# A two-branch transformer layer on one core: where the expert weights are converted during the dense units, and how the last hidden group is split

## The chip, the cores and the metric

One Trainium2 chip, one of its cores. The metric is the device time of one launch in microseconds. Engines are named as the profile names them: TensorE (PE; its weight loads PEld), VectorE (DVE), ScalarE (ACT), GpSimd (POOL) and SyncE (SP), which only issues DMAs here.

## The reference, cut to what matters

4,096 tokens of 256 values pass a layer norm, then two branches, whose outputs are added to the input.

```python
xn = _layernorm(x)
x = x + attn(xn, ...) + ffn(xn, ...)
# attn: gated linear attention, then x2 = attn_out + xn, and a dense MLP of 704 hidden values
n = _rms(x2, mlp_norm_w)
mlp = silu(n @ W_gate) * (n @ W_up) @ W_down
# ffn: 8 experts, each token to its best two
xn_ = rms_norm(xn, norm_scale); scores = xn_ @ w_router.T
_, ids = top_k(scores, 2); c = softmax(scores)[ids]
h = val * silu(gate);  y = h @ w_down[e].T;  out = sum(yk * c) + xn
```

The part around the change is the MLP with gate and up projections (256 to 2 x 704), silu(gate) * up, and the down projection (704 to 256), first with the dense weights for all tokens, then with the weights of 8 experts for 8,192 token-expert pairs.

## The kernel before, in words

**Two phases.** Phase 1 (body) runs the norm, attention and router over 32 tiles of 128 tokens, to about 285 us. Phase 2 (step) runs the MLPs over units. A unit is two tiles (256 rows); NU = 56 units: DU = 16 dense units (rows of the attention output, in order), PU = 31 sparse units of two tiles of one expert, and 9 sparse units of one tile. Steps 0 to 3 are interleaved with the last tiles of phase 1 and with the routing (places, slots, probabilities, regions: long rows of small VectorE instructions).

**One step.** Step i holds three units at once. TensorE (step, L1436 on): transposes of unit i (L1448, four of them into bank 0); up projection of unit i-1 in three groups n = 0, 1, 2 (helper three, L1281 to L1283: a product is hi*hi + hi*lo + lo*hi in fp16); down projection of unit i-2 (L1490 on, with L1496 and L1497). Groups 0 and 1 are two chunks of gate columns (bank gb) and two of up columns (bank vb), 24 matmuls; group 2 is mixed, since 704 = 5.5 x 128: gate chunk 4, then chunk GCOL[5], which holds the last 64 gate and the last 64 up columns, both in gb, and up chunk 4 in vb, 18 matmuls. The banks of a group alternate, so group n waits for hid of group n-2 (groups2). ScalarE: yo of unit i-3 (L791), xT_h of unit i (L796), for each group sg = Silu (L806; L808 to L810 for the mixed one), and hT_h, the high half of hid (high, L779). VectorE: xT_l (L1179), for each group hid (L1190; L1193 and L1196 for the mixed one), and hT_l, the low half (low, L1170; L1173 and L1174 for group 2, whose last 64 values move to other partitions). high and low of group n-1 stand behind group n's sg and hid; those of group 2 stand in the next step behind group 0. POOL: usc and ysc, scale columns per unit (L591, L619, L622), the add of y to the output by an accumulating DMA (L625; L628 for sparse units), gathers for sparse units (L594), and from step 4 to 14 six scatters a step of token number and weight (meta, L638), which SP loads back in one piece (L451) when all have landed. The first gather, for unit 16, needs that load.

**Expert weights on the side.** wall holds nine weights as fp16 high and low halves. While the dense units run, experts 1 to 8 are loaded in fp32 into two staging buffers (weights(e), L366 to L375: up 1,408 KB, down 768 KB), their maxima taken (amax_up L859 to L863, amax_dn L867), spread to all partitions by TensorE (spread, L1378), turned to scales (scale_up, scale_dn), the high halves written by ScalarE (hi_up L679, hi_dn L684 and L686) and the low halves by VectorE (lo_up L897, lo_dn L901 and L906). Experts 1 and 2 follow a schedule of their own (steps 0 to 4). For expert e from 3: in the odd step 2e-1 amax_up behind group 0, scale_up and amax_dn behind group 2, spread_up at the end of the up projection, hi_up (both halves) at the end; in the even step 2e spread_dn behind group 0, scale_dn and lo_up, hi_dn behind group 1, lo_dn behind group 2. SP's queue is in order: dense(r) loads the rows of unit r (L413) after the transposes of unit r-2, and weights(r/2+1), behind every even r, waits for lo_up and lo_dn of the expert that used the buffer before.

## Time and profile before

| | us |
|---|---|
| median of 3 runs | 971.5 |
| lowest and highest | 970.17, 978.72 |
| the profiled execution, its own time | 970.87 |
| its span in the trace | 969.0 |
| TensorE, matmuls busy | 859.4 |
| VectorE, ScalarE, POOL busy | 628.3, 540.1, 509.8 |

The span is 1.9 us shorter than the time of the execution. Busy time of matmuls counts overlapping matmuls once. Times in the trace are us from the span's start. The stages: phase 1 to about 285 us, dense units to 520, sparse units of two tiles to about 864, then those of one tile.

### The profile page before, as it was taken

What the parts mean: (1) busy time and instruction counts of PE and PEld (TensorE: products, weight loads), DVE (VectorE), ACT (ScalarE), POOL (GpSimd) and SP (SyncE); (2) the same over time, 40 slices, a digit from 0 to 9 for tenths busy, and PEclk for the clock granted to TensorE, in tenths of its full rate; (3) what the DMA queues carried; (4) which work ended last, traced back from release to release, by engine and by line L of the source; (5) the groups of instructions that cost most, each with busy time, mean ns of one, the idle gap of its engine ahead of it and who ended that gap; (6) DMA issues with size and microseconds to landing.
All of it is one profiled execution on the core that took longest, in us unless ns stands there. A gap on an engine that the chain in (4) does not pass through costs nothing.

```text
span 969.0 us, 27564 instructions
## 1 busy us (share of the span) xinstructions
PE 859.4 (89%) x8679; PEld 711.2 (73%) x8680; DVE 628.3 (65%) x1600; ACT 540.1 (56%) x1194; POOL 509.8 (53%) x676
## 2 busy tenths in 40 slices
PE   1779989989966778999879999999999999999995
PEld 1456667667645666888768888888888888888773
DVE  5799989989967788788886444444444444443331
ACT  1567767778745356566665545455445554544442
POOL 4357767767621046577634455555555555545332
PEclk9899999999978989999999999999999999999999
DMA  9341222215101339988942222322222222222110
GB/s 127 78 144 61 78 68 70 82 66 179 61 32 60 90 38 132 126 132 131 132 42 51 51 46 47 47 45 42 43 43 47 48 47 43 48 40 40 20 20 1
DMA packets 64129, 65.40 MB, mean 67 GB/s; under 512 B 18736, under 2 KB 59216, under 8 KB 64048
## 3 DMA queue, kind: packets, MB, share of 16 engines
q1 hardware_dynamic: 43152, 41.54, 20.4%
q0 software_dynamic: 20192, 22.05, 15.0%
q8 instruction: 44, 0.72, 0.3%
q10 hardware_dynamic: 704, 0.79, 0.3%
q14 instruction: 37, 0.30, 0.1%
HBM read 38.91 MB, written 26.35 MB: 67 GB/s over the span
## 4 chain that ended last, share of the span: by engine, by line
PE 51%; issue 18%; POOL 11%; DVE 7%; DMA 6%; ACT 3%; SPq 1%; POOLq 0%; DVEq 0%; ACTq 0%
PE bank L1281 16%; PE bank L1283 15%; PE bank L1282 15%; DMA xg<-rows 5%; POOL rhp L511 3%; PE bank L1448 2%; POOL qbd L542 2%; POOL og L521 2%; POOL xs L537 2%; DVE pm L859 2%; PE bank L1497 1%; PE bank L1496 1%; POOL b_sb L527 1%; DVE hid L1190 1%; ACT wall L679 1%
## 5 line engine op out<-in xcount | busy, mean ns | idle before, releaser
L1281 PE MATMUL bank<-xT_h,wall 128*128 128x256 f16 (+1 forms) x1232 | 329.9, 268 | 14.6 <-DVE hid L1190 12.6
L1283 PE MATMUL bank<-xT_h,wall 128*128 128x256 f16 (+1 forms) x1232 | 329.7, 268 | 0.0
L1282 PE MATMUL bank<-xT_l,wall 128*128 128x256 f16 (+1 forms) x1232 | 328.3, 267 | 0.0
L1281 PEld LDWEIGHTS bank<-xT_h,wall 128*128 (+1 forms) x1232 | 121.5, 99 | 35.6 <-DVE hid L1190 13.4
L1190 DVE SCALAR_TENSOR_TENSOR hid<-bank,usc,sg 128x512 f32<-128x512 f32 (+1 forms) x112 | 79.2, 707 | 98.5 <-PE bank L1283 94.6
L1281 PE MATMUL bank<-wall,hT_h 128*128 (+1 forms) x515 | 140.5, 273 | 1.8 <-DVE hT_h L1174 1.6
L1282 PE MATMUL bank<-wall,hT_h 128*128 (+1 forms) x515 | 140.5, 273 | 0.0
L1283 PE MATMUL bank<-wall,hT_l 128*128 (+1 forms) x515 | 140.4, 273 | 0.0
L1283 PEld LDWEIGHTS bank<-xT_h,wall 128*128 (+1 forms) x1232 | 121.5, 99 | 15.4
L1282 PEld LDWEIGHTS bank<-xT_l,wall 128*128 (+1 forms) x1232 | 122.0, 99 | 13.0
L628 POOL DMA_INDIRECT out_x<-yo,ids x71 | 114.2, 1608 | 28.8 <-issue 25.8
L806 ACT ACTIVATE sg<-bank,usc 128x512 f32<-128x512 f32 (+1 forms) x112 | 73.1, 654 | 91.5 <-PE bank L1283 86.7
L1179 DVE SCALAR_TENSOR_TENSOR xT_l<-bank,xT_h 128x512 f16<-128x512 f32 (+1 forms) x56 | 36.3, 649 | 127.2 <-ACT xT_h L796 127.0
L591 POOL COPY usc<-ext 128x2 f32 (+1 forms) x56 | 22.3, 399 | 170.3 <-DVE hid L1196 170.1
L779 ACT ACTIVATE hT_h<-hid 128x512 f16<-128x512 f32 (+1 forms) x168 | 99.2, 591 | 16.9 <-DVE hid L1190 13.1
L791 ACT ACTIVATE yo<-bank,ysc 128x256 f32<-128x256 f32 x103 | 43.5, 468 | 90.8 <-PE bank L1497 90.8
L638 POOL DMA_INDIRECT meta<-pairs,slot_i x64 | 72.4, 1130 | 28.6 <-issue 19.2
L594 POOL DMA_INDIRECT xg<-rows,idg x71 | 72.7, 1024 | 23.9 <-issue 23.9
L1170 DVE TENSOR_TENSOR hT_l<-hid,hT_h 128x512 f16<-128x512 f32 (+1 forms) x112 | 71.6, 639 | 0.0
L1193 DVE SCALAR_TENSOR_TENSOR hid<-bank,usc,sg 64x256 f32<-64x256 f32 (+1 forms) x56 | 26.3, 469 | 59.0 <-ACT sg L810 57.9
L808 ACT ACTIVATE sg<-bank,usc 64x256 f32<-64x256 f32 (+1 forms) x56 | 25.2, 451 | 68.5 <-PE bank L1283 68.3
L511 POOL TENSOR_TENSOR rhp<-rh,half 128x4 f32<-128x4 f32 x32 | 32.6, 1020 | 51.1 <-DVE rh L927 51.0
(248 smaller groups left out, 2005.0 us busy)
## 6 DMA issues: line engine op xcount, KB each, us to landing
stage_u<-in_wup SPq DMA_DIRECT2D x9, 1408.0 KB, 10.0
stage_d<-in_wdn SPq DMA_DIRECT2D x9, 512.0 KB
xin<-in_x SPq DMA_DIRECT2D x32, 128.0 KB, 2.2
rows<-xr SPq DMA_DIRECT2D x32, 128.0 KB, 1.9
rows<-n_sb SPq DMA_DIRECT2D x32, 128.0 KB, 1.7
out_x<-b_sb SPq DMA_DIRECT2D x32, 128.0 KB, 1.7
xg<-rows SPq DMA_DIRECT2D x16, 256.0 KB
out_x<-yo POOLq DMA_DIRECT2D x16, 256.0 KB, 17.5
```

The lines of the kernel that those rows point to most:

```text
L511: g.tensor_tensor(rhp[:], rh[:], half[:], ALU.pow).then_inc(sem("rhp_ready"), 1)
L594: g.indirect_dma_start(out=xg[:, x_.q, a, :], out_offset=None, in_=rows, in_offset=bass.IndirectOffsetOnAxis(ap=idg[:, x_.q, a:a + 1], axi ...
L628: g.indirect_dma_start(out=out, out_offset=bass.IndirectOffsetOnAxis(ap=ids[:, w.q, a:a + 1], axis=0), in_=yo[:, w.q, a, :], in_offset=Non ...
L638: g.indirect_dma_start(out=meta, out_offset=bass.IndirectOffsetOnAxis(ap=slot_i[:, m_, k:k + 1], axis=0), in_=pairs[:, m_, k, :], in_offse ...
L779: s.activation(hT_h[:, m_.q, 2 * n:2 * n + 2, 0:w], hid[:, g_, 0:2 * w].rearrange("p (c n) -> p c n", c=2), ACT.Copy).then_inc(sem("hth_re ...
L791: s.activation(yo[:, y.q, a, :], bank[5 + y.q][:, a * D:(a + 1) * D], ACT.Copy, scale=ysc[:, y.q, a:a + 1]).then_inc(sem("y_ready"), 1)
L806: s.activation(sg[:, g_, 0:2 * w], gb[:, 0:2 * w], ACT.Silu, scale=usc[:, m_.q, 0:1]).then_inc(sem("sg_ready"), 1)
L1170: v.tensor_tensor(hT_l[:, m_.q, 2 * n:2 * n + 2, 0:w], hid[:, g_, 0:2 * w].rearrange("p (c n) -> p c n", c=2), hT_h[:, m_.q, 2 * n:2 * n + ...
L1190: v.scalar_tensor_tensor(hid[:, g_, 0:2 * w], vb[:, 0:2 * w], usc[:, m_.q, 1:2], sg[:, g_, 0:2 * w], ALU.mult, ALU.mult).then_inc(sem("h_r ...
L1281: m.matmul(outp, hi, whi, start=first, stop=False, skip_group_check=True)
L1282: m.matmul(outp, hi, wlo, start=False, stop=False, skip_group_check=True)
L1283: return m.matmul(outp, lo, whi, start=False, stop=last, skip_group_check=True)
```

## The change

- Mixed chunk: GCOL[5] goes to vb instead of gb. g_done comes after gate chunk 4 alone; the third sg waits for v_done; VectorE makes hid of the group in one instruction of 128 partitions instead of two.
- high and low of the last group stand at the beginning of the next step, ahead of yo and of xT_l.
- Dense units read their scales from ext directly; POOL's usc and ysc copies stay for sparse units only, and POOL's waits for kap_ready and sd_steps go to ScalarE. POOL zeroes the tail of the last expert in step 16 instead of 15.
- amax_up is two instructions of half the size, behind groups 0 and 1 of the odd step; amax_dn stays behind group 2.
- Both spreads are made once, behind group 0 of the even step (spread_both), and scale_up and scale_dn follow there. hi_up and lo_up (one half each) stand behind groups 1 and 2 of the even step, hi_dn behind group 0 and lo_dn behind group 2 of the next odd step. Expert 2 follows the same order from step 4 on.
- hi_dn is one pass of ScalarE instead of two; lo_dn multiplies by the scale itself.
- SP loads up and down weights apart: the up part behind dense(even r), the down part behind dense(odd r), each with its own wait.

```diff
@@ sync
             def weights(e):
+                weights_up(e)
+                weights_dn(e)
+            def weights_up(e):
                 if e >= 2:
                     sp.wait_ge(sem("up_lo"), 2 * (e - 2) + 2)
+                sp.dma_start(stage_u[s_][:], ...)
+            def weights_dn(e):
+                if e >= 2:
                     dn_free(sp, e - 2)
...
                 if r % 2 == 0:
-                    weights(r // 2 + 1)
+                    weights_up(r // 2 + 1)
+                elif r // 2 + 1 <= E:
+                    weights_dn(r // 2 + 1)
@@ gpsimd
-                if i < NU:
+                if DU <= i < NU:
                     wait(pool, sem("h_ready"), groups(k_, 2))
                     g.tensor_copy(usc[:, q, :], ...)
-                if i == DU - 1:
+                if i == DU:
                     dn_free(pool, E - 1)
...
-                if 0 <= i - 2 < DU:
-                    g.tensor_copy(ysc[:, k_.q, :], ext[:, 2, 0:1].to_broadcast([P, 2])).then_inc(sem("ysc_ready"), 1)
@@ scalar
-                s.activation(st_, st_, ACT.Copy, scale=fd[:]).then_inc(sem("dn_fit"), 1)
-                act.wait_ge(sem("dn_fit"), e + 1)
-                s.activation(part(e, DNH, KH * D), st_, ACT.Copy).then_inc(sem("dn_hi"), 1)
+                s.activation(part(e, DNH, KH * D), st_, ACT.Copy, scale=fd[:]).then_inc(sem("dn_hi"), 1)
...
+                if 0 <= i - 2 < NU:
+                    high(u.back(2), 2, i - 2)
                 if 0 <= i - 3 < NU:
...
+                            act.wait_ge(sem("v_done"), m_.i * 3 + (n + 1))
+                            s.activation(sg[HT:P, g_, 0:w], bank[2 + 2 * g_][0:HT, w:2 * w], ACT.Silu, scale=gs_[0:HT])
                         if n > 0:
                             high(m_, n - 1, i - 1)
-                        elif i >= 2:
-                            high(m_.back(1), 2, i - 2)
-                        if n == 1 and i % 2 == 0 and 4 <= i <= DU:
-                            hi_dn(h)
+                        if i % 2 == 0 and 4 <= i <= DU:
+                            if n > 0:
+                                hi_up(h, n - 1)
+                        if i % 2 == 1 and 5 <= i <= DU + 1 and n == 0:
                             hi_dn(h)
-                    if i % 2 == 1 and 5 <= i < DU:
-                        hi_up(h + 1, 0)
-                        hi_up(h + 1, 1)
@@ vector
-                v.tensor_reduce(pm[:], stage_u[e % 2][:], AX, ALU.max, apply_absolute_value=True)
+                for k in ks:
+                    v.tensor_reduce(pm[:, k:k + 1], stage_u[e % 2][:, k, :], AX, ALU.max, apply_absolute_value=True)
...
-                v.tensor_tensor(part(e, DNL, KF * D), stage_d[...], part(e, DNH, KF * D), ALU.subtract)
+                v.scalar_tensor_tensor(part(e, DNL, KF * D), stage_d[...], fd[:], part(e, DNH, KF * D), ALU.mult, ALU.subtract)
...
+                if 0 <= i - 2 < NU:
+                    low(u.back(2), 2, i - 2)
                 if i < NU:
...
-                            v.scalar_tensor_tensor(hid[HT:P, g_, w:2 * w], gb[HT:P, w:2 * w], ...)
-                            dve.wait_ge(sem("v_done"), m_.i * 3 + (n + 1))
-                            v.scalar_tensor_tensor(hid[:, g_, 0:w], vb[:, 0:w], ...)
+                        v.scalar_tensor_tensor(hid[:, g_, 0:2 * w], vb[:, 0:2 * w], vs, sg[:, g_, 0:2 * w], ...)
...
-                        if A and n == 0:
-                            amax_up(h + 1, 1)
+                        if A and n < 2:
+                            amax_up(h + 1, 1, (n,))
                         if A and n == 2:
-                            scale_up(h + 1, fnw_sb, 7)
                             amax_dn(h + 1)
+                        if n == 2 and i % 2 == 1 and 5 <= i <= DU + 1:
+                            lo_dn(h)
                         if B and n == 0:
-                            scale_dn(h)
-                            lo_up(h, 0)
-                        if B and n == 1:
-                            lo_up(h, 1)
-                        if B and n == 2:
-                            lo_dn(h)
+                            dve.wait_ge(sem("all_dn"), h + 1)
+                            scale_up(h, fnw_sb, 7)
+                            scale_dn(h, 7, P)
+                        if B and n > 0:
+                            lo_up(h, n - 1)
@@ tensor
-                            chunk(gb[:, 0:w], GCOL[4])
-                            chunk(gb[:, w:2 * w], GCOL[5]).then_inc(sem("g_done"), 1)
+                            chunk(gb[:, 0:w], GCOL[4]).then_inc(sem("g_done"), 1)
+                            chunk(vb[:, w:2 * w], GCOL[5])
                             chunk(vb[:, 0:w], VCOL[4]).then_inc(sem("v_done"), 1)
-                        if n == 0 and i % 2 == 0 and 6 <= i <= DU:
-                            spread_dn(h)
-                    if i % 2 == 1 and 5 <= i < DU:
-                        spread_up(h + 1)
+                        if n == 0 and i % 2 == 0 and 4 <= i <= DU:
+                            pe.wait_ge(sem("am_up"), h)
+                            pe.wait_ge(sem("am_dn"), h)
+                            spread_both(h, bank[7])
-                    pe.wait_ge(sem("htl_ready"), groups(d, 2))
+                    pe.wait_ge(sem("htl_ready"), lows(d, 2))
```

## Rows read from the trace of the kernel before

**Rows 1.** Windows between starts of steps; columns: busy us (count), clock, DMA share.

```profile
core 0: us, PE busy (x) PEld busy (x) DVE busy (x) ACT busy (x) POOL busy (x), PEclk, DMA share, GB/s
352.80:371.84 19.04, 13.54 (x108) 11.06 (x107) 18.37 (x34) 6.56 (x13) 14.96 (x17) 0.91 0.79 121
...
388.36:402.29 13.93, 13.28 (x106) 11.35 (x107) 9.51 (x19) 5.17 (x10) 7.39 (x8) 0.90 1.05 164
...
427.16:452.01 24.85, 23.64 (x215) 20.85 (x214) 21.79 (x39) 17.00 (x27) 17.69 (x18) 1.00 0.89 141
452.01:478.10 26.09, 23.63 (x215) 20.83 (x213) 21.84 (x39) 17.14 (x27) 17.14 (x18) 1.00 0.93 127
...
506.73:531.40 24.67, 24.67 (x211) 21.54 (x212) 16.01 (x28) 13.77 (x22) 10.50 (x15) 0.93 0.33 54
531.40:860.00 328.60, 326.97 (x2975) 291.58 (x2974) 146.32 (x258) 165.41 (x315) 176.94 (x229) 1.00 0.27 46
```

**Rows 2.** Timeline of TensorE, the transposes that begin step 19.

```profile
542.73 0.60 PE L1448 MATMUL bank<-ident,xg 128*128 128x128 f32 x4
```

**Rows 3.** Waits of TensorE from 275 to 530 us: total, times, longest.

```profile
PE bank L1281 <- DVE hid L1190: 12.6, 3, 7.0
PE bank L1378 <- DVE pr L867: 9.4, 2, 7.9
PE bank L1378 <- DVE pr L863: 5.8, 6, 1.4
PE bank L1448 <- DMA xg<-rows: 5.7, 2, 3.9
```

**Rows 4.** Timeline of VectorE in steps 4 and 5.

```profile
347.74 0.75 DVE L1190 SCALAR_TENSOR_TENSOR hid<-bank,usc,sg 128x512 f32<-128x512 f32 x1 [2.58 <-ACT sg L806]
...
355.86 1.49 DVE L901 TENSOR_TENSOR wall<-stage_d,wall 128x1280 f16<-128x1280 f32 x1
357.38 0.42 DVE L906 TENSOR_TENSOR wall<-stage_d,wall 64x256 f16<-64x256 f32 x1
...
362.73 0.74 DVE L1190 SCALAR_TENSOR_TENSOR hid<-bank,usc,sg 128x512 f32<-128x512 f32 x1
```

**Rows 5.** Groups of VectorE in the pair of steps from 427.16 to 452.01.

```profile
L867 DVE TENSOR_REDUCE pr<-stage_d 128x1 f32<-128x1536 f32 x2 | 3.5, 1743 | 0.0
...
L859 DVE TENSOR_REDUCE pm<-stage_u 128x2 f32<-128x2816 f32 x1 | 3.1, 3086 | 0.0
...
L1170 DVE TENSOR_TENSOR hT_l<-hid,hT_h 128x512 f16<-128x512 f32 x4 | 2.7, 682 | 0.0
...
L1193 DVE SCALAR_TENSOR_TENSOR hid<-bank,usc,sg 64x256 f32<-64x256 f32 x2 | 1.0, 491 | 0.2
L1196 DVE SCALAR_TENSOR_TENSOR hid<-bank,usc,sg 128x256 f32<-128x256 f32 x2 | 1.0, 483 | 0.1
L1173 DVE TENSOR_TENSOR hT_l<-hid,hT_h 128x256 f16<-128x256 f32 x2 | 0.9, 444 | 0.0
```

**Rows 6.** Chain that ended last, 353 to 390 us; SP's issue of unit 13's rows.

```profile
358.45 0.39 SPq L413
...
362.34 25.98 DMA xg<-rows
...
445.51 0.59 SPq L413 DMA_DIRECT2D xg<-rows  x1
```

**Rows 7.** Timelines of ScalarE, POOL and TensorE from step 14 to step 16.

```profile
479.33 1.45 ACT L679 ACTIVATE wall<-stage_u,fu 128x1408 f16<-128x1408 f32 x1
480.69 0.82 ACT L791 ACTIVATE yo<-bank,ysc 128x256 f32<-128x256 f32 x2
...
484.63 0.97 POOL L638 DMA_INDIRECT meta<-pairs,slot_i  x1 [0.31 <-issue]
485.90 1.69 POOL L638 DMA_INDIRECT meta<-pairs,slot_i  x1 [0.30 <-issue]
...
506.73 0.66 PE L1448 MATMUL bank<-ident,xg 128*128 128x128 f32 x4 [3.60 <-DMA xg<-rows,idg]
```

**Rows 8.** Timeline of POOL, its last instruction.

```profile
962.30 1.58 POOL L628 DMA_INDIRECT out_x<-yo,ids  x1 [3.05 <-DMA out_x<-yo,ids]
```

More of the change, by code:

```diff
@@ L309, in groups, with lows, lows2 @@
         def groups(u, n):
+            return u.i * 3 + n + 1
+        def lows(u, n):
             return u.i * 4 + (1, 2, 4)[n]
+        def lows2(u, n):
+            return lows(u, n - 2) if n >= 2 else lows(u.back(1), n + 1)
         def groups2(u, n):
@@ L790, in step @@
                     for a in range(tiles(i - 3)):
-                        s.activation(yo[:, y.q, a, :], bank[5 + y.q][:, a * D:(a + 1) * D], ACT.Copy, scale=ysc[:, y.q, a:a + 1]).then_inc(sem("y_ready"), 1)
+                        s.activation(yo[:, y.q, a, :], bank[5 + y.q][:, a * D:(a + 1) * D], ACT.Copy,
+                                     scale=ysc[:, y.q, a:a + 1] if i - 3 >= DU else ext[:, 2, 0:1]).then_inc(sem("y_ready"), 1)
                 if i < NU:
@@ L798, in step @@
                     w = P * tiles(i - 1)
-                    act.wait_ge(sem("usc_ready"), m_.i + 1)
+                    if i - 1 >= DU:
+                        act.wait_ge(sem("usc_ready"), m_.i - DU + 1)
+                    elif i == 1:
+                        act.wait_ge(sem("kap_ready"), 1)
+                    gs_ = usc[:, m_.q, 0:1] if i - 1 >= DU else ext[:, 0, 0:1]
                     for n in range(3):
@@ L1161, in step @@
                 m_ = u.back(1)
[L1162 removed]
+                A, B = i % 2 == 1 and 5 <= i < DU, i % 2 == 0 and 4 <= i <= DU
                 def low(m_, n, r):
@@ L1244, in step @@
                         if i == 4 and n == 2:
-                            lo_dn(2)
                             regions()
-                elif i - 1 == NU:
-                    low(m_.back(1), 2, i - 2)
             body(NT // U, 0, NT)
```

104 lines of the change are left out of this document (38 added, 66 removed).

## The prediction

> **What bounds the kernel now.** I cut the span first where TensorE starts the transposes of a unit (L1448), so that each piece is one step, or one pair of steps, of the loop over units. T5 stands for the start of step 5 and so on: T5 = 352.80, T6 = 371.84, T7 = 388.36, T8 = 402.29, T10 = 427.16, T12 = 452.01, T14 = 478.10, T16 = 506.73, T18 = 531.40. From T18 to 860 us TensorE is busy 327.0 of 328.6 us at full clock [rows 1]; one step there takes 542.73 - 531.40 = 11.3 us [rows 2]. The change takes no matmul away, so those 328 us cannot shrink. The 16 dense steps are another matter. A pair of them takes 24.85 us where two full steps would take 22.7, and the first ones take 16 to 19 us each [rows 1]. What TensorE waits for there is VectorE 12.6 + 9.4 + 5.8 us, and rows of tokens 5.7 + 3.6 us [rows 3, 7]. So the question is how much of these 37 us goes, and what is late next. A group of 24 matmuls (a third of the up projection) is 24/104 of a step, 2.6 us; the mixed group of 18 is 2.0, the down projection of 34 is 3.7.
>
> **Steps 3 to 5: VectorE is the bound.** The 7.86 us before L1378 (step 4) and the 4.88 us before the third group of step 5 end on VectorE, which has no gap there but one of 2.58 us, waiting for sg behind the two conversions of expert 2 on ScalarE [rows 4]. In step 3 the change takes away the split of the last group, which now runs in the idle start of the step (0.44 us for its first half [rows 5], as much again for the second: 0.9), and the second hid of the merged chunk (0.49 + 0.48 becomes one of 0.75 [rows 4, 5]: 0.23 to 0.3). The maxima in two pieces cost 3.09 as before [rows 5], bounded by 0 below and 0.3 above for one more small instruction; I take 0.1. The spread comes 1.1 to 1.3 us earlier. In step 4 ScalarE now does sg before the conversions, so the 2.58 us gap goes, and the low half of the down weights (1.49 + 0.42 [rows 4]) leaves for step 5. Against this, the conversion of the first up half now has to be waited for (about 1 us). The hid that step 5 waits for, at 362.73, comes about 3.4 us earlier in all. TensorE then still waits some 2.9 us. After that group step 5 has no spread any more, which saves its wait of 0.6 and itself 0.3. Whether the third group, 18 matmuls, is again at half clock is worth 0 to 1.8 us. T6: **5 us earlier** (bounds 3 to 7).
>
> **Steps 6 and 7: the rows of unit 7.** The load of unit 7 is issued at 362.34 and lands 25.98 us later, behind all of expert 4's weights (2.18 MB), and TensorE waits for it; step 6 took 16.5 us. Now only the up part (1.44 MB) is ahead of it. Counted from the issue of unit 6's rows at 358.45, 2.7 MB took 29.9 us; 1.96 MB at that rate take 21.7. That issue hangs on the n_sb copy of the last tile, which on ScalarE follows step 4; with one pass of 1.5 us and the wait for VectorE less it moves to about 355, so the rows are there at 377. TensorE wants them at T6 + 11.9 = 378.7 (366.8 plus a step with a spread). That is close, and is one of the rivals. If they are there, step 6 takes 11.9 for 16.5: **4.6**. Step 7 took 13.93 with a mean clock of 0.90 behind the wait [rows 1]; at full clock and with no spread it takes 11.4: **2.5**.
>
> **The regular pairs.** Each odd step now ends with a spread that waits for the maxima of the up weights (3.09 us on VectorE between two hid): 5.8 us in six steps [rows 3, 5]. The change puts both spreads behind the first group of the even step. The maxima are then long done: an odd step's VectorE work after its first hid (at 3.9 us into the step) is 3.1 + 0.3 up maxima, two hid and two splits 2.5, 1.7 down maxima, and it ends at 12 us, before the spread at 11.4 + 3.1. The low half of the down weights, 1.9 us, follows and ends 2.5 us into the even step. Behind it are the split of the last group 0.9, xT_l 0.6 and hid 0.7: 4.7 us. TensorE needs this hid for its third group, 6.0 us in. Slack 1.3 us; so the moved work is hidden, and beyond 1.3 us it costs one for one. Over the pair VectorE has 21.79 us now [rows 1] and, with the two merged hid, 21.3 after [rows 5], out of 23.3. A pair should take 22.7 and the two spreads with their gaps; today's two cost 24.85 - 22.7 - 1.0 (the wait, 5.8 us over six) = 1.15, so between 0.3 and 1.15 for both in one place. I take 0.6: **23.3**. The three pairs from T8 to T14 took 24.87, 24.85 and 26.09 (two of them in [rows 1]), the last with 1.8 us for unit 13's rows, issued at 445.51 behind 2.18 MB [rows 6]. With the split they go out about 3 us earlier behind 1.44 MB, and arrive with several us to spare. 75.8 - 69.9 = **5.9**.
>
> **Units 14 to 17.** The first sparse unit needs every pair's meta row, loaded back and used for a gather. POOL scatters them six a step, and its step begins with the y of ScalarE. From y of unit 11 (480.69) to the transposes of unit 16 (506.73) is 26.0 us [rows 7]. This y was 2.6 us into step 14 because the conversions stood in front of it (479.33); they are gone from there, so y starts at 0.1. The chain behind it loses POOL's two copies (0.4 us). T16 can then not be before T14 + 25.7, while TensorE would be ready at + 23.4 + 0.3. The pair T14 to T16 takes 25.8 for 28.63: **2.8**, and a wait of about 2 us stays. A scatter issue takes 0.97 us, but 1.69 while VectorE runs the low half of a weight (484.63 and 485.90 [rows 7]); where the low halves now fall moves this chain by 0.7 either way. The Trainium skill (GPSIMD Engine Reference, Specifications) says that GpSimd shares its SBUF interfaces with VectorE and contends with VectorE instructions that have two SBUF inputs. By that rule the multiply-and-subtract from unscaled weights, still two SBUF inputs, would slow POOL in odd steps in place of even ones, and the sum would stay within that 0.7.
>
> Steps 16 and 17 pay something: POOL's gather for unit 17 has to wait for the scale of expert 8, now in step 16 (lands at about 11.4, wanted at 12), and the second up half of expert 8 is finished 0.4 us after TensorE wants to go on. They took 24.67 with clock 0.93; I take 24.9: **0.2 lost**.
>
> **Costed at nothing.** The removed usc and ysc copies, the removed pass of ScalarE and the mixed chunk's new order: TensorE waits for none of these in the sparse stage [rows 1], and there it doesn't matter that the third sg now waits for v. At the very end the last split comes 1.4 us earlier, as y no longer stands before it. But the last scatter-add (962.30) waits for the one before it, which hangs on unit 54's y [rows 8]. So nothing is won.
>
> Sum: 5 + 4.6 + 2.5 + 5.9 + 2.8 - 0.2 = 20.6 us. The profiled execution took 970.87, so 950.3; the median of the runs, 971.5, is 0.6 above it. I forecast **951 us**, with a range of its own of 946 to 956.
>
> **Rivals.**
> (a) The rows of units 7 and 8 are still the bound. If the load takes 26 us from its new issue at about 355.8, T7 is 381.8 and not 378.7, and step 7 is again at half clock for a while: 3.1 + 2.5 us, **957 us**. For it: the 25.98 us stand in the chain that ended last. Against it: a third fewer bytes are ahead.
> (b) VectorE becomes the bound of the pairs. It is at 21.3 of 23.3 us and the pieces depend on ScalarE's. If waits on hth and the conversions add 1.5 us a pair beyond the slack, the pairs stay at 24.85; 5.9 less 1.8, and as much of step 7's and of the pair T14 (1 us), are lost: **956 to 961 us**.
> (c) The change removes waits that only hide others, so that the scatter chain sets the whole stage: POOL is busy 17.7 us a pair [rows 1], with some 13 gaps of 0.3 between issues [rows 7] 21.6, without the copies 20.4 of 23.3 us. If POOL falls 1 us a step behind, T16 returns to where it was, less the gain of the first steps: **964 us**.
> (d) The slower side: the DMA engines saturate. Their share was 0.89 and 0.93 in the pairs [rows 1]; in a pair of 23.3 us it is 0.97. A dense load has 21 us from its issue. If each again takes 26 us, as in [rows 6], TensorE waits 5 us a pair and drops to half clock each time (2.5 us more): 5 pairs cost 37.5, and the forecast becomes **988 us**. It beats the kernel before from 4 us of wait a pair. Against it: the load that took 26 us stood behind 2.18 MB, and there are gaps of some us in each pair.
>
> **Chances.** Forecast 0.60; (a) 0.14, (b) 0.12, (c) 0.09, (d) 0.05. A difference of 1%, 9.7 us, is about what a measurement of this kernel can tell from none. Below 961.8 are the forecast, (a) and nearly all of (b): faster 0.84. Within 1%: (c) and the edge of (b): 0.11. Slower 0.05. The range reaches from 943 (clock never halved after T6, chain 2 us shorter) to 964, the end of (c).
>
> **What would show it.** Right: no wait before L1378 in the odd steps; T10 - T8 of 23.1 to 23.6; step 6 under 13 us; a wait for the gathered rows of 1.5 to 3.5 us at unit 16; the steps from T18 on still 11.3. Wrong: hid released waits before the third group of an even step (b), a wait for xg<-rows at unit 7 or later (a, d), or a longer wait at unit 16 with POOL's scatters back to back across steps (c).

## The result and the profile after

The kernel before ran in 975.61 us (median of 14 runs, 970.17 to 978.72) and the changed one in 965.77 us (14 runs, 959.62 to 971.47), ratio 0.9909 with a 95% interval of 0.989 to 0.9929. That is 9.8 us faster by the medians and 9 by the ratio, where 20.6 were forecast: a change of under 1%, to which the prediction gave a chance of 0.11, though clear of its interval. The 971.5 us that the prediction started from was the median of 3 of these 14 runs. The profiled execution after took 964.90 us (span 963.1); the one before was among the fastest of its kernel, so the profiles differ by 5.9 us only.

Windows of the changed kernel between the starts of its steps 5 and 6, 7 and 8, 10 and 12, 12 and 14, 16 and 18, and to 860 us, as in [rows 1]:

```profile
core 0: us, PE busy (x) PEld busy (x) DVE busy (x) ACT busy (x) POOL busy (x), PEclk, DMA share, GB/s
350.97:367.38 16.41, 13.19 (x106) 10.98 (x105) 16.00 (x25) 7.87 (x13) 12.98 (x12) 0.90 0.58 83
381.97:394.89 12.92, 12.92 (x104) 11.22 (x105) 8.28 (x11) 7.33 (x12) 7.49 (x8) 0.88 0.99 149
418.89:442.04 23.15, 23.15 (x214) 20.88 (x213) 20.69 (x38) 15.48 (x25) 15.37 (x14) 1.00 1.08 133
442.04:469.81 27.77, 25.04 (x214) 21.83 (x213) 22.21 (x38) 16.21 (x26) 16.30 (x15) 0.94 1.17 162
497.93:526.57 28.64, 25.12 (x212) 21.79 (x213) 16.72 (x32) 16.07 (x25) 12.68 (x15) 0.94 0.29 50
526.57:860.00 333.43, 331.69 (x3016) 295.77 (x3017) 144.64 (x232) 169.96 (x317) 177.25 (x230) 1.00 0.27 45
```

As in the prediction, T5 is the start of step 5, and so on. One pair (T10 to T12) is what was forecast: 23.15 us, with TensorE busy throughout. The next takes 27.77, and T16 to T18 takes 28.64 for 24.67. The share of the DMA engines can pass 1 because the records of their packets overlap. The waits of TensorE from 275 to 530 us [rows 3]:

```profile
PE bank L1281 <- DVE hid L1207: 10.7, 2, 7.5
PE bank L1378 <- DVE pr L884: 6.7, 1, 6.7
PE bank L1436 <- DMA xg<-rows,idg: 6.7, 2, 4.8
PE bank L1436 <- DMA xg<-rows: 6.0, 3, 2.7
```

The 5.8 us in six spreads are gone, and the two large waits for VectorE are shorter (10.7 for 12.6, 6.7 for 9.4); the waits for rows are not (6.0 for 5.7), and those for gathered rows have grown from 3.6 to 6.7. Where they stand, in TensorE's timeline (the transposes that begin steps 7, 16, 17 and 18):

```profile
381.97 0.47 PE L1436 MATMUL bank<-ident,xg 128*128 128x128 f32 x1 [2.62 <-DMA xg<-rows]
...
497.93 0.48 PE L1436 MATMUL bank<-ident,xg 128*128 128x128 f32 x1 [4.81 <-DMA xg<-rows,idg]
...
513.36 0.41 PE L1436 MATMUL bank<-ident,xg 128*128 128x128 f32 x2 [1.84 <-DMA xg<-rows,idg]
...
526.57 0.41 PE L1436 MATMUL bank<-ident,xg 128*128 128x128 f32 x2 [1.67 <-issue]
```

The chain of waits, in the pieces that answer to [rows 6, 7]:

```profile
350.58 5.82 DMA rows<-n_sb
356.45 0.39 SPq L431
356.89 0.47 SPq L383
357.41 24.52 DMA xg<-rows
381.97 1.13 PE bank L1436 x4
383.11 24.32 DMA xg<-rows
...
476.84 0.97 POOL meta L652
477.81 14.06 issue
491.89 0.32 POOL idg L602
492.21 0.46 issue
492.68 1.03 POOL xg L610
493.71 0.30 issue
494.01 3.88 DMA xg<-rows,idg
```

SP's issue of the load of the scattered rows:

```profile
484.71 0.37 SPq L471 DMA_DIRECT2D meta_sb<-meta  x1
```

The rows of unit 7 went out 4.9 us earlier (357.41) behind a third less weight, and took 24.5 us all the same. Before unit 16, GpSimd issues its last scatter from 476.84 to 477.81 and then stands still for 14 us: SP, which waits for all scatters to have landed, issues the meta load at 484.71, and it is there at 491.9.

### The profile page after: what moved, and what is told of

It is laid out like the page before. It is cut to its first block, busy times and chain, and to the rows that moved or that the text cites. A ratio compares the mean times of both kernels' runs of the same rounds, so it can differ in the third digit from the quotient of the medians.

```text
span 963.1 us, 27456 instructions
## 1 busy us (share of the span) xinstructions
PE 860.8 (89%) x8679; PEld 716.0 (74%) x8680; DVE 621.2 (64%) x1553; ACT 533.5 (55%) x1185; POOL 503.6 (52%) x644
## 4 chain that ended last, share of the span: by engine, by line
PE 50%; issue 18%; POOL 12%; DMA 11%; DVE 4%; ACT 2%; SPq 1%; POOLq 0%; another core or an unknown queue 0%; DVEq 0%; ACTq 0%
PE bank L1281 16%; PE bank L1283 15%; PE bank L1282 14%; DMA xg<-rows 7%; POOL rhp L531 3%; PE bank L1436 2%; DMA stage_u<-in_wup 2%; POOL qbd L562 2%; POOL og L541 2%; POOL xs L557 2%; POOL b_sb L547 1%; ACT wall L693 1%; PE bank L1484 1%; PE bank L1483 1%; DMA xg<-rows,idg 1%
## 5 line engine op out<-in xcount | busy, mean ns | idle before, releaser
L1281 PE MATMUL bank<-xT_h,wall 128*128 128x256 f16 (+1 forms) x1232 | 330.1, 268 | 12.0 <-DVE hid L1207 10.7
L1207 DVE SCALAR_TENSOR_TENSOR hid<-bank,usc,sg 128x512 f32<-128x512 f32 (+1 forms) x120 | 82.9, 691 | 160.9 <-PE bank L1283 114.4
L1283 PEld LDWEIGHTS bank<-xT_h,wall 128*128 (+1 forms) x1232 | 121.5, 99 | 15.3
L791 ACT ACTIVATE hT_h<-hid 128x512 f16<-128x512 f32 (+1 forms) x168 | 99.4, 592 | 29.5 <-DVE hid L1207 28.2
L828 ACT ACTIVATE sg<-bank,usc 128x512 f32<-128x512 f32 (+1 forms) x80 | 51.2, 639 | 88.9 <-PE bank L1283 86.4
L610 POOL DMA_INDIRECT xg<-rows,idg x71 | 77.0, 1084 | 24.4 <-issue 23.6
L607 POOL COPY usc<-ext 128x2 f32 x40 | 16.0, 401 | 135.9 <-DVE hid L1207 135.6
L808 ACT ACTIVATE yo<-bank,ysc 128x256 f32<-128x256 f32 x71 | 30.3, 471 | 67.8 <-PE bank L1484 67.1
L1281 PEld LDWEIGHTS bank<-wall,hT_h 128*128 128x128 f16 x515 | 50.6, 98 | 8.0 <-issue 0.7
L1282 PEld LDWEIGHTS bank<-wall,hT_h 128*128 128x128 f16 x515 | 50.5, 98 | 6.4
```

The costliest lines, as they stand in the source:

```text
L610: g.indirect_dma_start(out=xg[:, x_.q, a, :], out_offset=None, in_=rows, in_offset=bass.IndirectOffsetOnAxis(ap=idg[:, x_.q, a:a + 1], axi ...
L791: s.activation(hT_h[:, m_.q, 2 * n:2 * n + 2, 0:w], hid[:, g_, 0:2 * w].rearrange("p (c n) -> p c n", c=2), ACT.Copy).then_inc(sem("hth_re ...
L828: s.activation(sg[:, g_, 0:2 * w], gb[:, 0:2 * w], ACT.Silu, scale=gs_).then_inc(sem("sg_ready"), 1)
L1207: v.scalar_tensor_tensor(hid[:, g_, 0:2 * w], vb[:, 0:2 * w], vs, sg[:, g_, 0:2 * w], ALU.mult, ALU.mult).then_inc(sem("h_ready"), 1)
L1281: m.matmul(outp, hi, whi, start=first, stop=False, skip_group_check=True)
L1282: m.matmul(outp, hi, wlo, start=False, stop=False, skip_group_check=True)
```

## The experiments

Ratios are to the kernel before, in rounds of the same batch. Batches ran on different chips, where the kernel before took 973.5 to 988.9 us, so only ratios are compared across them. The columns give the lengths between starts of transposes in the one profiled execution of each; the forecast had 69.9, 25.8 and 24.9 in the last three.

| kernel | ratio (95%) | T5-T8 | T8-T14 | T14-T16 | T16-T18 |
|---|---|---|---|---|---|
| before | 1 | 49.5 | 75.8 | 28.6 | 24.7 |
| h0_before | 0.9995 (0.9967 to 1.0024) | 56.4 | 81.4 | 31.0 | 24.4 |
| after | 0.9909 (0.989 to 0.9929) | 43.9 | 74.9 | 28.1 | 28.6 |
| c0_after | 0.9932 (0.9906 to 0.9958) | 46.3 | 78.2 | 35.4 | 29.1 |
| e1_whole_reload | 1.0143 (1.0108 to 1.0178) | 60.3 | 83.6 | 33.6 | 28.9 |
| e2_kap_late | 0.9917 (0.9883 to 0.9951) | 46.1 | 77.6 | 34.0 | 28.4 |
| e3_scatter8 | 0.9905 (0.9873 to 0.9937) | 56.7 | 81.0 | 23.2 | 27.3 |
| f1_rows_first | 0.992 (0.9887 to 0.9953) | 44.3 | 69.9 | 32.2 | 29.1 |
| f2_rows_act | 0.9892 (0.9855 to 0.9929) | 41.3 | 70.7 | 30.5 | 29.3 |
| f3_dn_cut | 0.9891 (0.9855 to 0.9926) | 41.3 | 76.6 | 25.0 | 27.1 |
| f5_all | 0.9866 (0.9829 to 0.9903) | 40.5 | 76.9 | 23.3 | 27.0 |
| g1_best | 0.9859 (0.982 to 0.9898) | 41.2 | 85.5 | 23.2 | 27.2 |
| g3_plain_out | 0.9878 (0.9833 to 0.9924) | 46.1 | 71.7 | 26.6 | 30.0 |
| g4_up_cut | 0.9877 (0.9842 to 0.9912) | 42.0 | 71.7 | 30.0 | 28.6 |
| g5_before_split | 0.991 (0.9875 to 0.9946) | 46.2 | 76.0 | 27.1 | 24.7 |
| h1_last_expert | 0.9892 (0.9847 to 0.9936) | 48.8 | 80.1 | 26.4 | 25.2 |
| h2_best | 0.9883 (0.9847 to 0.9919) | 50.2 | 77.0 | 32.2 | 25.2 |
| h3_no_scatter | 0.9645 (0.9614 to 0.9675) | 39.3 | 69.5 | 23.2 | 29.3 |
| h4_best | 0.981 (0.9776 to 0.9844) | 44.5 | 75.1 | 28.2 | 27.9 |
| h5_before_no_scatter | 0.9745 (0.9716 to 0.9775) | 45.5 | 74.5 | 24.8 | 23.8 |

**The two kernels again** (no edit).

> The changed kernel again, unchanged: a second profile beside the first, and times in the same rounds as the experiments. Theory D (the dense rows land late because the DMA engines are shared, not because of the order of issue): rows of units 7 to 9 again land 23 to 26 us after their issue, T7 381 to 383, end at T55 within 1 us of the first profile. Rival L (luck of one execution): the landing times of rows differ by several us between the two profiles, and T16 by over 2 us.

> The kernel before, unchanged, for a second profile. If the split of the gain by steps found between the two first profiles is no accident of one execution, the starts of the transposes of units 6, 8, 14 and 18, counted from unit 5, are within 1.5 us of the first profile's (19.0, 49.5, 125.3 and 178.6).

For the changed kernel rival L held: T7 was 386.7 for 382.0 and T16 514.4 for 497.9. The second expectation missed. The kernel before took 56.4 and not 49.5 us from T5 to T8, with 10.92 us of wait for the rows of unit 7 in place of 3.89:

```profile
400.42 0.90 PE L1448 MATMUL bank<-ident,xg 128*128 128x128 f32 x3 [10.92 <-DMA xg<-rows]
```

The changed kernel varied as much from T14 to T16 (28.1 and 35.4). The second profiles come from batches in which the kernel before took 989 and 987 us, the first from one with 975.6, so that how much of this is the chip and how much the single execution isn't shown. While the dense units run, the stage lengths of one profiled execution are good to 7 us and no better. What follows rests on the ratios, and on stages only where the difference is large or the releaser names it.

**The split reload: undone, and alone.**

```diff
 # e1_whole_reload, from after        # g5_before_split, from before
-  weights_up(r // 2 + 1)             -  weights(r // 2 + 1)
-  elif r // 2 + 1 <= E:              +  weights_up(r // 2 + 1)
-      weights_dn(r // 2 + 1)         +  elif r // 2 + 1 <= E:
+  weights(r // 2 + 1)                +      weights_dn(r // 2 + 1)
```

> The changed kernel with one edit undone: SP loads both halves of an expert's weights at one place, as before. It leaves the rest of the change in. Theory D: 0.7 MB more stand ahead of rows of every odd unit from unit 7, whose load then takes 26 us or more from its issue, so T7 comes 1 to 3 us later and the whole 2 to 5 us later than the changed kernel. Rival V (VectorE and ScalarE set the steps, the split reload is worth nothing): within 1 us of the changed kernel.

> The kernel before with only the split reload of the change: the down weights are loaded behind the rows of the odd unit. Theory R (the split gives the rows of odd units 0.70 MB less to wait for, and that alone is worth something): step 6 and the rows of unit 13 gain 2 to 4 us together, 2 to 4 us faster than the kernel before. Rival N (in the kernel before VectorE sets the pairs, the split is needed only because the change moves the low half of the down weights one step later): within 1.5 us of the kernel before.

Without the split the change is 1.4% slower than the kernel before: the low half of the down weights now ends some 3 us into the next even step (at 373.3), SP waits for it to reload the buffer, and unit 7's rows stand behind that wait in SP's queue until 375.46. TensorE stands 18.49 us:

```profile
400.94 0.90 PE L1434 MATMUL bank<-ident,xg 128*128 128x128 f32 x3 [18.49 <-DMA xg<-rows]
```

```profile
375.46 8.88 SPq L431 DMA_DIRECT2D xg<-rows  x2
```

The bytes have little to do with it: from its issue the load takes 25.4 us, about as in the changed kernel (24.5), but the issue comes 18 us later. So this part of the split is needed only because of the rest of the change. Alone in the kernel before, the split gives 0.991, more than expected by either theory, and as much as the whole change (0.9909). There no row is late, and the load of unit 7, behind the same bytes as in the changed kernel, takes 17.0 us from its issue (view of DMA issues, 356 to 365 us):

```profile
xg<-rows SPq DMA_DIRECT2D x1, 256.0 KB, 17.0
```

On top of the split, the VectorE part adds nothing that these intervals can show; the next runs look for the reason.

**Order, queue and bytes of the loads.** First the rows ahead of the weights on SP; then the rows of units 8 to 15 on ScalarE's queue.

```diff
 # f1_rows_first
     dense(Unit(r // 2, r % 2, r))
-    if r % 2 == 0:
-        weights_up(r // 2 + 1)
-    elif r // 2 + 1 <= E:
-        weights_dn(r // 2 + 1)
+    if r % 2 == 1:
+        weights_up(r // 2 + 1)
+    elif r > 6:
+        weights_dn(r // 2)
+weights_dn(E)
 # f2_rows_act: SP issues dense(r) for r < 8 only; ScalarE's step, ahead of xT_h
+    if 6 <= i < DU - 2:
+        s.dma_start(xg[:, q], rows[...unit i + 2...]).then_inc(sem(f"x_den{q}"), 16)
```

> The changed kernel, but SP issues the rows of each unit ahead of the half load of weights that stood before them (rows 7, up 4, rows 8, down 4, rows 9, up 5 and so on). Same bytes, same queue. Theory O (order: the rows' packets stand in the queue behind 1.44 or 0.70 MB of weights): from unit 7 to 15 rows land under 10 us after their issue, all waits for xg<-rows go, with the half clock behind them, 8 to 20 us faster than the changed kernel. Rival S (the DMA engines are saturated, order or not: GpSimd's scatters and adds take the time): rows still take over 18 us, or the up weights come late in their place, under 4 us gained.

> The changed kernel, but ScalarE issues the rows of units 8 to 15, on its own queue, right after the transposes that free the buffer; SP keeps the weights. Theory O (what delays the rows is the queue that they share with the weights): rows land 5 to 12 us after their issue, since the engines then take packets of both queues by turns; waits for units 8 to 15 go, unit 7's stays (2 to 5 us): 6 to 15 us faster than the changed kernel. Rival S (the engines are saturated): the rows take over 18 us from another queue too.

Both take the waits for rows away (none in f1, 1.5 us in f2), and T8 to T14 is then 69.9 and 70.7 us, for 69.9 forecast. Neither is clearly faster than the changed kernel: theory O holds for the rows and rival S for the time. In f1 the up weights come late in the rows' place (median 19.7 us from issue to landing, 15.0 in the changed kernel), and step 7 takes 17.6 us with a wait of 3.5 us for hid in it; in both the wait before unit 16 grows to 7 us or more:

```profile
500.14 0.69 PE L1437 MATMUL bank<-ident,xg 128*128 128x128 f32 x2 [7.61 <-DMA xg<-rows,idg]
```

On ScalarE's queue the rows take 11.6 us in the median. The Trainium skill (DMA: Bandwidth & Descriptors, section on queues, rings and completion order) says that a DMA engine takes the rings of different queue rows by turns, packet by packet; the run agrees in that rows from another queue no longer stand behind all of the up weights, and shows that 11.6 us are left even so.

Then the bytes. f3_dn_cut loads 320 of the 704 rows of down weights for experts 4 to 8, g4_up_cut half of their up weights; g3_plain_out writes the dense outputs without adding them to the base.

```diff
 # f3_dn_cut
-sp.dma_start(stage_d[s_][:, 0:KF - 1, :], wdn[e, 0:(KF - 1) * P, :]...
+c_ = KF - 1 if e < 4 else 1
+sp.dma_start(stage_d[s_][:, 0:c_, :], wdn[e, 0:c_ * P, :]...
 # g4_up_cut
+c_ = NUP if e < 4 else NUP // 2
+sp.dma_start(stage_u[s_][:, :, 0:c_], wup[e, :, :, 0:c_]...
 # g3_plain_out
-g.dma_start(out[...], yo[:, w.q], accum_op=ALU.add)
+g.dma_start(out[...], yo[:, w.q])
```

> The changed kernel, but for experts 4 to 8 only 320 of the 704 rows of the down weights are loaded (old values stay in the staging buffer, all other work is done on them). Rows of even units from 8 have 0.31 MB ahead of them in place of 0.70; rows of odd units keep 1.44 MB. Theory O/S (the load on the DMA engines delays the rows): odd units' rows land 2 to 4 us earlier, 3 to 8 us faster. Rival W (only the 1.44 MB of the up weights, issued 0.5 us ahead of the rows, count): rows of units 7, 9, 11, 13 land as before, within 2 us, and the time is within 2 us.

> The changed kernel, but for experts 4 to 8 only half of each row of the up weights is loaded (0.72 MB of 1.44; old values stay in the staging buffer, all other work is done on them). Theory O (the rows of odd units wait for the 1.44 MB ahead of them): they land 8 to 12 us earlier, no waits for xg<-rows, step 6 takes 12 to 12.5 us, and what is left is the wait at unit 16, 4 to 8 us; 5 to 10 us faster. Rival H (what holds them up is not these bytes but GpSimd's packets): under 3 us faster.

> The changed kernel, but the outputs of the 16 dense units are written plainly and not added to what stands in DRAM (the base term is lost; the same bytes are written). In the changed kernel the 1 KB packets of these adds hold an engine for 215 ns on average in 352 to 470 us, against 126 ns for SP's 1 KB packets. Theory A (the adds' read and write is what takes the engines from the loads): rows land 3 to 6 us earlier, waits for rows under 4 us in all, 4 to 8 us faster. Rival B (the engines are busy with the weights, an add costs little more than a write): within 2 us of the changed kernel.

By ratio they are at 0.989, 0.988 and 0.988, with intervals that overlap the changed kernel's. With fewer down weights the waits for rows stay (5.8 us for 6.0), as rival W has it, and without the adds too (5.6). With half of the up weights the waits for rows are gone, as expected (one of 2.3 us at unit 8 stays, whose releaser the trace doesn't name), and 8.5 us of waits for gathered rows stand at units 16 and 17. So the bytes ahead of the rows do matter to the rows; but 3.6 MB less to load (five times 0.72) move the time by some 3 us (0.9877 for 0.9909, not clear of noise), as other waits take their place.

**The scatters.** Four tiles a step in place of three; then all but the first of the 64 left out, in either kernel.

```diff
 # e3_scatter8
-for m_ in range(3 * (i - 4), min(3 * (i - 4) + 3, NT)):
+for m_ in range(4 * (i - 4), min(4 * (i - 4) + 4, NT)):
 # h3_no_scatter (after), h5_before_no_scatter (before)
+    if m_ == 0 and k == 0:
         g.indirect_dma_start(out=meta, ...)
-sp.wait_ge(sem("meta_out"), 16 * NT * TOPK)
+sp.wait_ge(sem("meta_out"), 16)
```

> The changed kernel, but GpSimd scatters the meta rows of four tiles in a step in place of three, so that the last is out about two steps earlier. Theory G (the chain y of unit 11, scatters, meta load, gather sets T16): the wait of 4.81 us at unit 16 goes or falls under 1.5 us, the clock stays full, and with it the wait for expert 8's scale falls too: 4 to 7 us faster. Rival P (GpSimd has no room: with eight scatters in place of six a step is 2 us longer on it, and the output adds and buffers come late): the steps from T6 to T12 grow by 1 to 2 us each and the gain is eaten, 0 or slower.

> The changed kernel without 63 of the 64 scatters of pairs to meta (so the sparse units fetch and add padding; all their matmuls are done). The meta load then waits for nothing but the down weights of expert 8. Theory D (the scatters hold the DMA engines and with them the rows): waits for xg<-rows under 2 us in all, unit 16's wait gone, 6 to 12 us faster in steps 5 to 17. Rival E (the scatters' 8 B packets take 2% of the engines and cost nothing; the weights and the adds fill them): waits for rows as before, 4 to 7 us in all, and only the wait at unit 16 (4.8 us) goes.

> The kernel before without 63 of the 64 scatters of pairs to meta, as was done to the changed kernel. Theory X (the forecast's VectorE part is right and the DMA engines under the scatters took the gain): without scatters the kernel before has no waits for rows, but keeps its VectorE waits in the odd steps (pairs of 24.5 to 24.9 us against 23.15 in the changed kernel), and the changed kernel is 10 to 15 us faster than it. Rival Y (the change's other parts are worth nothing beside the split reload, which is then worth nothing either): under 5 us between the two.

Earlier scatters do what theory G says (no wait at unit 16, T14 to T16 23.2 us) and what they gain is lost ahead of it: 12.24 us of wait for the rows of unit 8. The denser scatters also go with longer loads: from 350 to 480 us rows land 27.5 us after issue in the median and up weights 24.1, against 17.4 and 21.9 in c0_after of the same batch. Without scatters the changed kernel falls to 0.9645 and the kernel before to 0.9745, some 26 and 25 us, twice and more what theory D expected. All of it lies ahead of unit 18: from T18 to the end of the span these versions take 436.4 and 437.6 us, as their kernels do with scatters, though the sparse units then fetch padding. The view of DMA issues, 350 to 480 us (KB each, median us from issue to landing), after and then without scatters:

```profile
q1 hardware_dynamic: 8309, 13.84, 69.9%
q0 software_dynamic: 4696, 2.69, 28.7%
...
stage_u<-in_wup SPq DMA_DIRECT2D x5, 1408.0 KB, 15.0
xg<-rows SPq DMA_DIRECT2D x10, 256.0 KB, 15.3
```

```profile
q1 hardware_dynamic: 17632, 14.10, 38.4%
q0 software_dynamic: 2799, 2.75, 16.3%
...
stage_u<-in_wup SPq DMA_DIRECT2D x5, 1408.0 KB, 6.5
out_x<-yo POOLq DMA_DIRECT2D x11, 256.0 KB, 5.6
xg<-rows SPq DMA_DIRECT2D x10, 256.0 KB, 6.6
```

The same megabytes on SP's queue (13.84 and 14.10; the meta load, in packets of a few bytes, now falls into the stretch) hold the engines for 69.9% of the time with scatters and 38.4% without, and rows land 6.6 us after issue in place of 15.3 (the median of those loads whose landing the trace gives). That time counts from SP's issue, so it isn't GpSimd's own work on the scatters that it loses. The scatters' own records are next to nothing: 1,024 packets of 64 B (8,192 pairs of 8 B), 22 us of engine time in all, or 1.4 us on 16 engines. Rival E, which argued from this, fell. What they cost shows in everybody else's packets: in 350 to 480 us SP's 1 KB packets take 120 ns on average with scatters and 52 without, the 5,632 B ones 521 and 260. It is not that each takes twice as long: half of the 1 KB packets take 46 ns or less in both versions, but with scatters 315 of 6,472 take over 0.5 us, 380 of their 779 us in all, and without them 12 of 6,656, 10 of 349 us. A few packets stand for long. The Trainium skill (DMA: Bandwidth & Descriptors, Specifications) says that under 512 B a DMA engine does a read-modify-write, and these writes are of 8 B. The run agrees that small writes are dear beyond their bytes; what the long packets stand for was not tried (the size of the writes, their number, or the place that they are written to), and the two versions also free GpSimd of issuing the scatters.

Windows of h3_no_scatter from T5 to T8, to T14, to T16 and to T18, then of h5_before_no_scatter:

```profile
353.90:393.23 39.33, 36.35 (x318) 31.88 (x317) 36.78 (x62) 23.71 (x38) 6.38 (x5) 0.96 0.58 148
393.23:462.69 69.46, 69.46 (x638) 62.67 (x637) 64.48 (x112) 47.52 (x75) 7.19 (x6) 1.00 0.54 143
462.69:485.85 23.16, 23.16 (x215) 20.89 (x214) 21.50 (x38) 15.85 (x25) 4.87 (x5) 1.00 0.64 73
485.85:515.12 29.27, 25.17 (x215) 21.65 (x213) 20.14 (x37) 16.79 (x27) 11.76 (x15) 0.94 0.23 39
```

```profile
357.48:402.93 45.45, 37.58 (x320) 32.31 (x319) 41.09 (x76) 24.77 (x43) 11.92 (x12) 0.92 0.54 144
402.93:477.39 74.46, 70.26 (x639) 62.66 (x638) 65.19 (x115) 51.04 (x79) 14.98 (x18) 1.00 0.50 133
477.39:502.18 24.79, 23.42 (x215) 20.89 (x214) 21.73 (x39) 16.98 (x27) 6.17 (x9) 1.00 0.53 39
502.18:526.00 23.82, 23.12 (x212) 20.61 (x211) 17.43 (x29) 16.88 (x26) 10.37 (x15) 1.00 0.26 45
```

Here, with no row late in either kernel, the change is seen without the waits for rows. It gains 6.1, 5.0 and 1.6 us, TensorE is busy for all of the 92.6 us from T8 to T16, and then it loses 5.5 us between T16 and T18. By the ratios (0.9745 and 0.9645, from two batches) it is worth some 10 us, the lower end of theory X, and no more than the change is worth with scatters; rival Y fell.

**Steps 16 and 17.** The gathers of unit 17 ahead of the wait for expert 8's scale (e2); the last expert's down weights converted at the end of step 16 (h1).

```diff
 # e2_kap_late, GpSimd's step
-    pool.wait_ge(sem("kap_ready"), R)
+if i == DU:
+    gathers()
+    pool.wait_ge(sem("kap_ready"), R)
 # h1_last_expert, ScalarE, and VectorE in the same way with lo_dn
-if i % 2 == 1 and 5 <= i <= DU + 1 and n == 0:
+if i % 2 == 1 and 5 <= i < DU and n == 0 or i == DU and n == 2:
     hi_dn(h)
```

> The changed kernel, but POOL issues the gathers of unit 17 before it waits for the scale of expert 8. Theory K (the wait of GpSimd for that scale delays the gather of unit 17): the wait of 1.84 us at unit 17 goes, with some of the half clock behind it, so T18 comes 2 to 4 us earlier and the whole is 2 to 4 us faster. Rival T (TensorE is slow there from the wait before unit 16, or from expert 8's second up half on ScalarE): the wait moves into step 17's hid or up groups, gain under 1 us.

> The changed kernel, but the last expert's down weights are converted at the end of step 16 (both halves), not in step 17. Theory L (the waits of 1.84 us at unit 17 and 1.67 us at unit 18 in the changed kernel are TensorE's waits for the last low halves, which the change puts a step later): the wait of 1.67 at unit 18 goes, and the half clock behind it, the one at unit 17 stays; 1.5 to 3 us faster. Rival G (TensorE waits there for gathered rows, whose releaser is only inferred): T18 stays within 0.5 us.

With the gathers early the same wait stands at unit 17, now put down to expert 8's second up half, so the gather was not what ended it, and the time is that of c0_after within the intervals (rival T):

```profile
526.98 0.63 PE L1442 MATMUL bank<-ident,xg 128*128 128x128 f32 x4 [1.83 <-DVE wall L920]
```

In h1 the wait at unit 18 is gone and T16 to T18 takes 25.2 us for 27 to 29; the wait at unit 17 stays:

```profile
523.92 0.63 PE L1440 MATMUL bank<-ident,xg 128*128 128x128 f32 x4 [1.83 <-DMA xg<-rows,idg]
...
535.30 0.60 PE L1440 MATMUL bank<-ident,xg 128*128 128x128 f32 x4
```

Both waits are thus for the low halves of the last expert (theory L), which every sparse unit may need and which the change makes late. For unit 18 the experiment shows it; for unit 17 it is the releaser that the trace names, as nothing moved that half.

**Versions meant to be faster.** f5_all is f1, e2 and e3 together. g1_best is f2, e2 and e3, with the meta load issued by ScalarE in step 14. h2_best is g1 with four tiles a step from step 9 on only, and h1. h4_best is h2, but GpSimd issues the meta load, where it waits for it:

```diff
 # h4_best, from h2_best
-    if i == DU - 2:                                   # ScalarE
-        act.wait_ge(sem("meta_out"), 16 * NT * TOPK)
-        s.dma_start(meta_sb[:], meta...)
+if i + 1 == DU:                                       # GpSimd
+    pool.wait_ge(sem("meta_out"), 16 * NT * TOPK)
+    g.dma_start(meta_sb[:], meta...)
```

> The order of rows first, four tiles of scatters a step and the gathers of unit 17 ahead of the wait for the scale, together. If each takes away a separate wait (rows 12.8 us, gathers 8.5 us in the profile of the changed kernel in these runs), they add: the stage ends 20 to 28 us earlier than the changed kernel. If the scatters saturate the DMA engines, the earlier scatters bring back waits for rows, as they did alone (22.1 us of waits against 12.8), and the gain is that of the rows first alone, within 3 us.

> Rows of units 8 to 15 from ScalarE's queue, four tiles of scatters a step, the meta load from ScalarE's queue in step 14, and the gathers of unit 17 ahead of the wait for the scale. Theory T (two limits lie beside each other: rows up to unit 15, and the chain scatters, meta load, gather; each hides the other): with both gone the wait at unit 16 is under 1 us, the one at unit 17 under 1 us, and the time is 10 to 18 us under the changed kernel's (ratio to the kernel before 0.975 to 0.981). Rival S (the DMA engines are saturated, so that what is won at one load is lost at another): 0.985 or more.

> As the version with rows and meta load on ScalarE's queue, but the scatters are four tiles a step from step 9 on only (three before), and the last expert's down weights are converted in step 16. Theory M (four tiles of scatters a step delay the down weights of experts 5 and 6, which cost 8 and 7 us there, and only in the steps around 8): no step from 8 to 15 over 13.5 us, no wait over 1 us at unit 16; ratio to the kernel before 0.975 to 0.982. Rival S (saturated DMA engines give and take): 0.985 or more.

> As the last version, but GpSimd itself issues the meta load at the start of step 15, where it has to wait for it anyway, so that ScalarE no longer stands for 10.7 us in step 14 behind the landing of the scatters. Theory M: step 14 takes 12 us for 20.9, unit 16 waits under 3 us for its gather; ratio to the kernel before 0.977 to 0.983. Rival S (the scatters land at the rate of the DMA engines; whoever waits for them, the time goes at unit 16): 0.986 or more, with a wait of 5 us or more at unit 16.

The first three stay at 0.986 to 0.988. In f5 and g1 the wait at unit 16 is gone and steps 8 and 11 are long (17.0 and 13.3 us in f5, 20.4 and 18.8 in g1). In step 8 VectorE stands behind late down weights (4.3 and 7.8 us). In step 11 it does not; in g1 it is ScalarE that stands ahead of yo, where the kernel makes it wait for the output add of two units before (the trace doesn't name the releaser):

```profile
402.24 1.75 DVE L897 TENSOR_REDUCE pr<-stage_d 128x1 f32<-128x1536 f32 x1 [7.81 <-DMA stage_d<-in_wdn]
...
446.17 0.47 ACT L813 ACTIVATE yo<-bank,ext 128x256 f32<-128x256 f32 x1 [7.21 <-remote]
```

Theory M, that only the early scatters do this, was too hopeful, for h2 has a row wait of 7.85 us at unit 7 and a step of 16.6. In h2 ScalarE itself stood 10.66 us, since the last scatter, issued at 477.55, landed at 494.5 only. The chain of waits and ScalarE's timeline:

```profile
477.55 16.86 DMA meta<-pairs,slot_i
494.51 0.38 ACTq L826
```

```profile
494.94 0.60 ACT L827 ACTIVATE xT_h<-bank 128x512 f16<-128x512 f32 x1 [10.66 <-DMA meta<-pairs,slot_i]
```

h4 without that is at 0.981, 1.0% under the changed kernel's ratio with intervals that do not touch, and beats both kernels (the changed kernel was measured in other batches). The ratio is that of theory M; the wait of 4.83 us at unit 16 and 6.9 us for weights on VectorE are nearer to rival S.

## Why the prediction was wrong

By its own steps, forecast starts against measured ones: T8 390.2 and 394.9, T14 460.1 and 469.8, T16 485.9 and 497.9, T18 510.8 and 526.6, and the end 950.3 and 964.9. The loss is 4.7, 5.0, 2.3 and 3.7 us, less 1.1 in the tail.

- **Steps 3 to 5, VectorE: right.** T6 came 4.5 us earlier for 5, and TensorE still waits 3.2 us for hid in step 5, where 2.9 were forecast.
- **The regular pairs, VectorE's work: right.** 23.15 us where rows were there, for 23.3; 69.9 and 70.7 for the three in f1 and f2, where the rows' waits were taken away, and 69.5 without scatters. In g4 (71.7) and f5 (76.9) no row is late either, and the three are longer: in f5 behind late down weights in step 8, in g4 for a reason that isn't shown. Rival (b), pairs of 24.85 us set by VectorE's own work, fell with the rest.
- **The rows of unit 7: the step that failed first.** "1.96 MB at that rate take 21.7" took the DMA time for a rate of bytes. Counted in the same way, from the issue of unit 6's rows, it was 25.5 us, and 24.5 from the load's own issue. A third fewer bytes ahead shortened the load by 1.5 us (25.98 before), while in g5_before_split the same bytes took 17.0 us; leaving out 1,008 packets of 64 B brought rows down to 6.6 us. T7 was 382.0, where rival (a) put it, in part by luck: the issue came 1.6 us later than it assumed and the load was 1.5 us shorter. Unit 13 waited 2.73 us where "several us to spare" were forecast. What the prediction put at nothing is what the scatters do to the DMA engines. It counted them only as time of GpSimd's issue; without them 44 of the 99% that the two queues hold of the engines from 350 to 480 us are gone.
- **Units 14 to 17, the chain to unit 16: mis-sized.** From y of unit 11 to the transposes of unit 16 it was to take 25.6 us, as before less two copies, and T16 was to come 25.8 after T14. It took 27.6 us and T16 came 28.1 after T14. GpSimd's issue of the scatters was 0.7 us shorter than before, as y to last scatter shows (6.5 for 7.2 us). The landing of the last scatter took 1.2 us more (7.9 from issue to SP's meta load, for 6.7), and the transposes came 1.0 us later behind the meta load. Of the 28.1 us, 14 are GpSimd's wait for scatters and meta load to land, which the prediction carried along unpriced. In c0_after T16 came 28.3 us after the last scatter's issue, for 21.1 here. The price of rival (c), 964, is close to the measured median by luck; its mechanism, GpSimd a step behind, did not happen, as its last scatter was out 20 us ahead of unit 16. Scatter issues beside VectorE's low halves did get longer, up to 2.4 us for 0.97, but the longest, at 403.19 and 427.22, stand in even steps still, where the prediction had them in odd ones.
- **Steps 16 and 17: the term "0.2 lost" was 4.0** (5.5 without scatters). The second up half of expert 8 costs 1.84 us, not 0.4 (by the releaser that the trace names in e2); the down half, one step later, 1.67 us at unit 18, which the prediction had not seen, though it wrote down that low halves move one step back. The two are 3.5 us of the 4.0.
- **The tail: "nothing is won" was 1.1 us short.** From T18 to the end of the span it took 437.6 us before and 436.5 after, and the same in every profiled execution of either family within 0.4 us.
- Rival (d) holds in its cause (the DMA engines are full by their records, shares 0.99 to 1.17 in three of the windows above, in which packets that stand count too) and not in its size: 6.0 us of waits for rows, not 5 a pair.

So the forecast was right in what it said of VectorE's work and wrong in what it said of the DMA engines. Of its 20.8 us up to T16, 13.8 are there between the two versions without scatters (from T4, 166.1 and 152.3 us). The other 7 it expected from waits for rows and for the gather; these hang on the DMA engines and did not go. The 4 to 5 us at units 17 and 18 come off again.

Without scatters the change is worth some 10 us as well, so they alone are not what is missing from the 20.6. How the measured 9.8 us divide is open. The split reload alone has the ratio of the whole change, so the parts do not add, and in which steps of an ordinary run each acts can't be read from single profiles, which vary too much.

## What to carry to other kernels

Before a term counts on a load arriving sooner, see what the DMA engines do at that time, not how many bytes are ahead of it; and if there are small scatters in flight, run once without them, as their own records don't show what they cost others. Where work is moved a step later in a loop, look at the last pass: whoever waits for its result has no next step to hide it. And take a stage's length from a second profile before explaining it.

## What the hardware showed that was not expected

- 64 scatters of 128 elements of 8 B, issued over 11 steps, cost 25 us of a 988 us kernel, while their recorded packets fill 1.4 us of the 16 engines. SP's 1 KB packets took 120 ns on average beside them and 52 without, with the same median of 46: a few packets of over 0.5 us make the difference.
- In h2_best the last scatter, issued at 477.55, landed 17 us later (in the changed kernel 8 us), so that the time of issue is no measure of when their data is there.
- The kernel before took 973.5 to 988.9 us in different batches, a spread of 1.6%, more than the change is worth; ratios in the same rounds kept their intervals under 0.5% either way. Between the two profiles of the kernel before (spans 969.0 and 989.1) the difference lies wholly ahead of T18: 5.3 us up to T5, 14.7 from T5 to T18 and 0.2 behind it. Whether the scatters cost as much on the faster chips wasn't measured.
